# A transformer block with adaLN and routed experts: the merge taken strip by strip, its first loads issued earlier, five buffers in the final sums

## The edit

Four things are changed. The merge's loop goes over 16 strips instead of 8 batches, and strip s is projected in the iteration that turns back strip s - 3 (`LAG`); statistics and normalising stay in pairs of strips, in the odd iterations; the shared FFN strips 3 to 6 start in iterations 11, 13, 15 and 17, and the experts' first two weight splits stand inside the last shared FFN strips. The loads of the merge's first two batches are issued ahead of attention's last two stores instead of behind them. The final sums use five buffers, work in place and store from the buffer they loaded into; the sums on GpSimd begin two blocks earlier (`FIRST_SUM`), and at the end five strips' loads are issued at once, each later one behind a store. Of the preparation of the gated bias's parts, four roundings move from GpSimd to ScalarE.

```diff
--- before.py
+++ after.py
@@ -93,7 +93,8 @@
...
@@ -193,10 +194,12 @@
                 for b in range(2):
                     batch(2 * i + b, b)
             for b in range(2):
-                batch(NB - 2 + b, b, more=False)
+                sp.wait_ge(stored[b], 16)
             for n in range(2):
                 sp.dma_start(kept["xin"][n], x_dram[n]).then_inc(kept_in, 16)
                 sp.dma_start(kept["o"][n], scr["o"].rearrange("n h (r c e) -> n (h r) c e", c=C, e=E)[n]).then_inc(kept_in, 16)
+            for b in range(2):
+                batch(NB - 2 + b, b, more=False)
             sp.wait_ge(kept_in, 16 * (12 + 4))
             for b in range(2):
                 sp.wait_ge(stored[b], NB // 2 * 16)
@@ -247,22 +250,13 @@
             pool.wait_ge(rows_in, 16)
             pool.wait_ge(wo_in, 32)
-            bog, parts = flat(kept["bog"][:, :, :]), kept["bog_parts"]
             for dst, source in ((kept["bog"], bo), (kept["wog"], wo)):
                 nc.gpsimd.tensor_tensor(dst[:, :, :], rows[:, 0, :, :],
                                         source[:, :].unsqueeze(1).to_broadcast([P, NB, E]), ALU.mult).then_inc(bog_p, 1)
-            pool.wait_ge(bog_p, 2)
-            nc.gpsimd.tensor_copy(bog_round[:, :], bog).then_inc(bog_p, 1)
-            pool.wait_ge(bog_p, 3)
+            pool.wait_ge(bog_a, 1)
             nc.gpsimd.tensor_tensor(bog_rest[:, :], bog, bog_round[:, :].bitcast(F32), ALU.subtract).then_inc(bog_p, 1)
-            pool.wait_ge(bog_p, 4)
-            nc.gpsimd.tensor_copy(bog_next[:, :], bog_rest[:, :]).then_inc(bog_p, 1)
-            pool.wait_ge(bog_p, 5)
-            nc.gpsimd.tensor_copy(parts[0:32, :], bog[0:32, :]).then_inc(bog_p, 1)
-            pool.wait_ge(bog_p, 6)
-            nc.gpsimd.tensor_copy(parts[32:64, :], bog_rest[32:64, :]).then_inc(bog_p, 1)
-            pool.wait_ge(bog_p, 7)
+            pool.wait_ge(bog_a, 2)
             nc.gpsimd.tensor_tensor(parts[64:96, :], bog_rest[64:96, :], bog_next[64:96, :].bitcast(F32), ALU.subtract)
         @block.scalar
@@ -345,6 +339,12 @@
                     batch(2 * i + b, b)
             for b in range(2):
                 batch(NB - 2 + b, b, more=b == 0, far=False)
+            act.wait_ge(bog_p, 1)
+            nc.scalar.activation(bog_round[:, :], bog, ACT.Copy).then_inc(bog_a, 1)
+            nc.scalar.activation(parts[0:32, :], bog[0:32, :], ACT.Copy)
+            act.wait_ge(bog_p, 3)
+            nc.scalar.activation(bog_next[:, :], bog_rest[:, :], ACT.Copy).then_inc(bog_a, 1)
+            nc.scalar.activation(parts[32:64, :], bog_rest[32:64, :], ACT.Copy)
         @block.vector
         def _(dve):
@@ -646,8 +646,9 @@
         part = [three(at(14, b, W), SC) for b in range(2)]
         ehid = [three(at(0, b, HC * BT), HC) for b in range(2)]
         y = [three(at(4, b, Q * E), Q) for b in range(RY)]
-        cy = [[three(at(6, 2 * b + k, W), SC) for k in range(2)] for b in range(2)]
-        cout = [three(at(10, b, W), SC) for b in range(2)]
+
+        RC = 5
+        cy = [[three(at(6, 2 * b + k, W), SC) for k in range(2)] for b in range(RC)]
         o_in, x_in, w1_in, b2_in = sems("o_in", 2), sems("x_in", 2), sem("w1_in"), sem("b2_in")
         setup_v, b2_v = sem("setup_v"), sem("b2_v")
@@ -665,9 +666,9 @@
         w_high_a, w_low_v, eup_mm, egelu_a, edown_mm, ebiased_v, y_v, y_sent = (
             sem("w_high_a"), sem("w_low_v"), sem("expert_up_mm"), sem("expert_gelu_a"), sem("expert_down_mm"),
             sem("expert_biased_v"), sem("y_v"), sems("y_sent", RY))
...
@@ -688,11 +689,13 @@
         chunks = lambda u: slice((u % 2) * SC, (u % 2) * SC + SC)
-        MIDDLE = {5: 3, 6: 4, 7: 5, 8: 6}
-        END = {4: (0, 1, 2), 8: (7, 8, 9, 10)}
+
+        LAG = 3
+        UPS = {11: 3, 13: 4, 15: 5, 17: 6}
+        END = {HS + LAG - 1: (0, 1, 2), STRIPS + LAG - 1: (7, 8, 9, 10)}
         AFTER = {3: 11, 10: 12, 17: 13, 24: 14, 31: 15}
-        FIRST_SUM = BLOCKS + 5
+        FIRST_SUM = BLOCKS + 3
         sum_after = {FIRST_SUM + 4 * u: u for u in range(HS)}
         sent_of = lambda j, blocks: (blocks - j + RY - 1) // RY * Q * 16
@@ -722,23 +725,21 @@
                 sp.dma_start(ex[b][:, :, :], slots[m]).then_inc(ex_in[b], 16)
             def load_results(u):
-                b = u % 2
+                b = u % RC
                 if u == 0:
                     sp.wait_ge(shared_v, STRIPS)
                 if u % HS == 0:
                     for j in range(RY):
                         sp.wait_ge(y_sent[j], sent_of(j, (u // HS + 1) * BLOCKS))
-                if u > 1:
-                    sp.wait_ge(sum_p, min(u - 1, HS))
-                    need(sp, sum_v, u - 1 - HS)
+                need(sp, stored[b], 16 * (u // RC))
                 for k in range(2):
                     sp.dma_start(cy[b][k], tokens[k, u // 2, :, chunks(u), :]).then_inc(cy_in[b], 16)
             def store(u):
-                b = u % 2
-                sp.wait_ge(cout_p, min(u + 1, HS))
-                need(sp, cout_v, u + 1 - HS)
-                sp.dma_start(out_dram[u // 2, :, chunks(u), :], cout[b]).then_inc(stored[b], 16)
+                b = u % RC
+                sp.wait_ge(sum_p, min(u + 1, HS))
+                need(sp, sum_v, u + 1 - HS)
+                sp.dma_start(out_dram[u // 2, :, chunks(u), :], cy[b][0]).then_inc(stored[b], 16)
             sp.dma_start(flat(b2[:, :, :]), io["b2"].partition_broadcast(P)).then_inc(b2_in, 16)
             for n in range(2, NB):
@@ -764,13 +765,14 @@
                     load_results(sum_after[m])
                 if m - 3 in sum_after:
                     store(sum_after[m - 3])
+            for u in range(HS, HS + RC):
+                load_results(u)
             for u in range(HS, STRIPS):
-                load_results(u)
-                if u > HS:
-                    store(u - 1)
-            store(STRIPS - 1)
-            for b in range(2):
-                sp.wait_ge(stored[b], STRIPS // 2 * 16)
+                store(u)
+                if u + RC < STRIPS:
+                    load_results(u + RC)
+            for b in range(RC):
+                sp.wait_ge(stored[b], (STRIPS - b + RC - 1) // RC * 16)
         @block.gpsimd
         def _(pool):
@@ -796,17 +798,14 @@
                         y[b][:, q, :], None).then_inc(y_sent[b], 16)
             def sum_up(u):
-                b = u % 2
-                pool.wait_ge(cy_in[b], 32 * (u // 2) + 32)
-                if u > 1:
-                    pool.wait_ge(stored[b], 16 * (u // 2))
-                n = u // 2
-                nc.gpsimd.tensor_tensor(cout[b], cy[b][0], cy[b][1], ALU.add).then_inc(sum_p, 1)
-                pool.wait_ge(sum_p, u + 1)
-                nc.gpsimd.tensor_tensor(cout[b], cout[b], rows[:, 1, n:n + 1, :].to_broadcast([P, SC, E]),
-                                        ALU.mult).then_inc(cgated_p, 1)
+                n, b = u // 2, u % RC
+                both = cy[b][0]
+                pool.wait_ge(cy_in[b], 32 * (u // RC) + 32)
+                nc.gpsimd.tensor_tensor(both, both, cy[b][1], ALU.add).then_inc(both_p, 1)
+                pool.wait_ge(both_p, u + 1)
+                nc.gpsimd.tensor_tensor(both, both, rows[:, 1, n:n + 1, :].to_broadcast([P, SC, E]), ALU.mult).then_inc(cgated_p, 1)
                 pool.wait_ge(cgated_p, u + 1)
-                nc.gpsimd.tensor_tensor(cout[b], cout[b], x1[:, n, chunks(u), :], ALU.add).then_inc(cout_p, 1)
+                nc.gpsimd.tensor_tensor(both, both, x1[:, n, chunks(u), :], ALU.add).then_inc(sum_p, 1)
             pool.wait_ge(slot_v, 1)
             scatter(0, range(2 * TH))
@@ -913,30 +912,27 @@
             for r in range(2):
                 turn_o(r)
-            for n in range(NB + 1):
-                if n < NB:
-                    for r in range(2):
-                        project(2 * n + r)
-                        if n + 1 < NB:
-                            turn_o(2 * n + 2 + r)
-                if n in MIDDLE:
-                    shared_ups(MIDDLE[n])
-                if n > 0:
-                    for r in range(2):
-                        turn_xn(2 * n - 2 + r)
-                    turn_back(2 * n - 2)
-                if n in MIDDLE:
-                    shared_downs(MIDDLE[n])
-                if n > 0:
-                    turn_back(2 * n - 1)
-                if n in END:
-                    first_u, *others = END[n]
+            for s in range(STRIPS + LAG):
+                if s < STRIPS:
+                    project(s)
+                if s >= LAG:
+                    turn_xn(s - LAG)
+                if s + 2 < STRIPS:
+                    turn_o(s + 2)
+                if s in UPS:
+                    shared_ups(UPS[s])
+                if s - 1 in UPS:
+                    shared_downs(UPS[s - 1])
+                if s >= LAG:
+                    turn_back(s - LAG)
+                if s in END:
+                    first_u, *others = END[s]
                     shared_ups(first_u)
```

(102 more changed lines are left out.)

## What the kernel has to compute

```python
mod = (silu(c) @ wmod).reshape(8, 6, 1, 128)
sa, ca, ga, sb, cb, gb = (mod[:, j] for j in range(6))
ga, gb = (sign(g) * maximum(abs(g), 0.25) for g in (ga, gb))
h = layernorm(x) * (1 + ca) + sa
# attention runs over the 16 heads inside each token (softmax over the last axis of a 16x16 table);
# its output is read back as (n, s, e) after the head and token axes were exchanged
x = x + ga * (attention(h) @ Wo.T + bo)
h = layernorm(x) * (1 + cb) + sb
logits = h @ gate_w + gate_b
top_w, top_i = top_k(logits, 2); gw = softmax(top_w)
out = sum over the 2 chosen experts e of gw_e * (gelu(h @ w1[e] + b1[e]) @ w2[e] + b2[e])
shared = gelu(h @ ws1 + bs1) @ ws2 + bs2
return x + gb * (out + shared)
```

## Baseline

| what | value |
|---|---|
| median of 3 runs | 974.16 us (964.4 to 976.8) |
| the profiled execution | 971.48 us, span 969.6 us |
| attention, until VectorE's last operation | 0 to 391.0 us |
| merge, from its first matmul to the router's choice of the first half | 401.7 to 466.2 us |
| merge of the second half, shared FFN and both scatters' start, to the experts' first matmul | 466.2 to 602.7 us |
| expert blocks, to the last result scatter's issue | 602.7 to 934.9 us |
| final sums of the last 8 strips, from their first load | 937.2 to 969.6 us |
| busy over the span | TensorE 84%, VectorE 68%, GpSimd 65%, ScalarE 39% |
| busy in 430 to 445 us, of 15 us | TensorE 9.61, VectorE 6.98, ScalarE 6.01, GpSimd 0 |
| granted TensorE clock | 0.77 in 430 to 445 us, 1.00 in 612 to 780 us |
| DMA in 930 to 970 us | share 0.52, 167 GB/s |

### Its profile

How to read it: one execution, slowest core, us unless ns; L and a number is a source line. 1 busy time by engine, 2 the same in 40 slices (tenths; PEclk the granted TensorE clock), 3 DMA queues, 4 the chain that set the end, 5 groups by cost and what they waited for, 6 DMA issues and landing times.

```text
span 969.6 us, 16093 instructions
## 1 busy us (share of the span) xinstructions
PE 815.3 (84%) x5241; PEld 717.9 (74%) x5241; DVE 661.0 (68%) x1311; ACT 382.1 (39%) x786; POOL 630.7 (65%) x404
## 2 busy tenths in 40 slices
PE   4898999999999995356878787999999979999930
PEld 3787888888888885356466556899998979999830
DVE  4379898989999989254544354466555557777745
ACT  4323324141423100163645532465556436555510
POOL 1979597988879796100067742577777766888850
PEclk9999999999999998587899989999999989999975
DMA  4871010101010000452031121344444254756626
GB/s 166 259 226 25 19 44 1 44 1 43 0 43 22 1 22 1 155 192 97 13 108 50 53 61 34 106 148 133 132 132 151 92 175 149 223 165 214 194 97 198
DMA packets 73436, 96.70 MB, mean 100 GB/s; under 512 B 26432, under 2 KB 47696, under 8 KB 73232
## 3 DMA queue, kind: packets, MB, share of 16 engines
q1 hardware_dynamic: 64272, 77.00, 26.1%
q0 software_dynamic: 9088, 18.76, 5.6%
HBM read 58.20 MB, written 37.52 MB: 99 GB/s over the span
## 4 chain that ended last, share of the span: by engine, by line
PE 21%; POOL 18%; DVE 7%; issue 6%; ACT 3%; DMA 2%; SPq 0%; DVEq 0%; POOLq 0%; ACTq 0%
POOL results_scratch L794 11%; PE ps L878 5%; PE ps L910 4%; POOL slots_scratch L786 4%; PE ps L870 3%; PE ps L859 2%; DMA feed_space<-results_scratch 2%; PE ps L840 2%; PE ps L899 1%; POOL feed_space L809 1%; PE ps L901 1%; PE ps L900 1%; POOL feed_space L806 1%; POOL feed_space L804 1%; DVE feed_x L1072 1%
## 5 line engine op out<-in xcount | busy, mean ns | idle before, releaser
L218 POOL TENSOR_TENSOR attend_qk_prod<-attend_qkv 128x2048 f32<-128x2048 f32 x64 | 235.5, 3707 | 65.6 <-ACT attend_qkv L301 65.6
L552 PE MATMUL ps<-attend_qk_prod,ident 128*128 128x256 f32 x1024 | 229.1, 381 | 0.0
L786 POOL DMA_INDIRECT slots_scratch<-feed_h_rows,feed_slot x128 | 126.0, 984 | 150.2 <-DVE feed_slot L1173 111.8
L552 PEld LDWEIGHTS ps<-attend_qk_prod,ident 128*128 128x128 f32 x1024 | 195.1, 192 | 29.0
L794 POOL DMA_INDIRECT results_scratch<-feed_space,feed_row x156 | 156.0, 1000 | 75.6 <-issue 40.3
L1015 ACT ACTIVATE feed_space<-ps,b 128x256 f32<-128x256 f32 x312 | 123.0, 475 | 146.3 <-PE ps L901 146.1
L899 PE MATMUL ps<-feed_x_high,w_high 128*128 128x256 f32 x312 | 96.4, 309 | 15.3 <-DVE w_low L1189 8.1
L421 DVE TENSOR_REDUCE attend_sums<-attend_pv_prod_dve 128x128 f32<-128x2048 f32 x48 | 107.7, 2269 | 0.0
L414 DVE TENSOR_TENSOR attend_pv_prod_dve<-ps,attend_qkv 128x2048 f32<-128x2048 f32 x48 | 107.1, 2258 | 0.0
L910 PE MATMUL ps<-feed_w,feed_space 128*128 128x128 f32 x768 | 93.8, 276 | 0.0
L910 PEld LDWEIGHTS ps<-feed_w,feed_space 128*128 128x128 f32 x768 | 89.9, 193 | 0.0
(11 more groups left out here) (162 smaller groups left out, 1380.5 us busy)
## 6 DMA issues: line engine op xcount, KB each, us to landing
feed_w<-in_w_parts SPq DMA_DIRECT2D x48, 256.0 KB
slots_scratch<-attend_blank SPq DMA_DIRECT2D x13, 780.0 KB, 10.7
feed_ex<-slots_scratch SPq DMA_DIRECT2D x78, 130.0 KB, 2.9
feed_space<-results_scratch SPq DMA_DIRECT2D x32, 256.0 KB
mod_rows<-in_w_parts SPq DMA_DIRECT2D x30, 256.0 KB, 3.1
attend_x<-in_x SPq DMA_DIRECT2D x8, 512.0 KB, 4.4
o_scratch<-attend_out SPq DMA_DIRECT2D x8, 512.0 KB, 3.4
merged<-in_x SPq DMA_DIRECT2D x8, 512.0 KB, 3.6
```

The source lines that it names most:

```text
L218: nc.gpsimd.tensor_tensor(qk_prod[c % QK_RING][:, :, :, :], q.unsqueeze(3).to_broadcast([P, D, H, H]), kk.unsqueeze(2).to_broadcast([P, D, ...
L552: last = nc.tensor.matmul(score[g][:, j, :], ident[:, :], flat(qk_prod[c % QK_RING][:, d, :, :]), start=d == 0, stop=d == D - 1)
L786: nc.gpsimd.indirect_dma_start(scr["slots"], bass.IndirectOffsetOnAxis(ap=slot[h][:, k, t:t + 1], axis=0), h2_rows[h][:, t, :], None).then ...
```

## A guess before measuring

The prediction took the merge to be bound by a chain hopping between engines, experts by TensorE and GpSimd. Five terms, together minus 29 or 30 us, gave 944 us, range 930 to 959.

## Measured

The kernel now needs 3.8% less time.

The changed kernel takes 935.26 us (median of 4 runs, 932.6 to 936.64) against 972.69 us before (median of 4 runs, 964.4 to 976.8); the ratio is 0.9622, 95% interval 0.9553 to 0.9691. The profiled executions have spans of 934.8 and 969.6 us.

A forecast was written before the change was run, and what follows sets the result against it.

The forecast's parts named there:

- The five terms: Whole kernel: start minus 5, merge halves minus 7 and 6, handover minus 2 and one more, tail minus 8.
- the two merge terms: Merge: strip order shortens the pairs of strips, minus 7 in the first half and minus 6 in the second.
- the handover and tail terms: Handover to experts: minus 2 and one more for GpSimd's earlier sums; final sums at the end: minus 8.
- The start: Gap between attention and merge: with four loads ahead, only the last store's landing is left, minus 5 us.
- The first half of the merge: First four pairs of strips: joins leave the turning back's path, 11 to 12 us a pair, minus 7 us.
- The second half of the merge: Pairs beside shared FFN: gelus and two table loads stay in series on ScalarE, 16 to 17 us, minus 6.
- The handover and the earlier sums: Experts' first weights split inside the shared FFN, minus 2 us; GpSimd's sums start two blocks earlier, one more.
- The tail: Final sums: five buffers keep the queue full, refills wait for stores; 24 to 25 us, minus 8.
- The way to the other side: Normalising delays modulate, merge gains nothing, bandwidth holds tail: minus 10 to 14, about 962 us; chance of within 2%: 0.14.

## Looking back

### Why the prediction was right in its direction and size, and where its terms missed

**Main cause.** The kernel got faster because the merge goes by strips: one strip of 512 tokens per iteration, turned back three strips after its projection, instead of a whole batch of two strips per iteration. With that loop alone, everything else as before, the kernel took 950.08 us instead of 973.0 (ratio 0.9726); with everything but that loop it took 963.93 us (0.9888). The stretch from the merge's first matmul to the experts' first took 201.0 us before and 200.5 with the loop put back, and 174.6 to 179.9 us in all four kernels that go by strips.

**The forecast and the sum.** Forecast were 944 us in a range of 930 to 959; measured were 935.26. The five terms came to 29 or 30 us; the traces show 34.8. The total is close partly by luck, as misses cancelled: the two merge terms together were almost 10 us too small and the start's 1.8, the handover and tail terms 7.0 too large, and 1.5 us came from stages without a term.

**The start, forecast minus 5, measured minus 6.8.** The step was that with four loads issued ahead of attention's last store, instead of behind it, only that store has to land before the merge. It was right: the gap from that store to the merge's first matmul fell from 10.69 to 3.92 us, where the forecast left 5.7.

**The first half of the merge, forecast minus 7, measured minus 10.0.** The step was that the joins (the additions of the projection to x) leave the path of the turning back, and that a pair of strips then takes "11 to 12 us a pair at the mixed clock". At the mixed clock it does: 11.3 us where 0.85 was granted. What was mis-sized is the clock: the two other pairs ran at full clock and took 9.6 us. Before, the three pairs took 13.1, 13.9 and 13.9 us at 0.87, 0.75 and 0.75. The pairs after:

```profile
410.73:420.36 9.63, 7.32 (x64) 6.85 (x63) 5.89 (x28) 5.89 (x14) 0.00 (x0) 1.00 0.50 161
420.36:431.66 11.30, 8.42 (x59) 7.95 (x58) 5.79 (x28) 5.90 (x14) 0.00 (x0) 0.85 0.41 140
431.66:441.30 9.64, 6.76 (x59) 6.28 (x58) 5.79 (x28) 5.89 (x13) 0.00 (x0) 1.00 0.49 163
```

The old order in the otherwise changed kernel, so with the short gap in front, had one pair at nearly the same clock as the second of these:

```profile
423.85:437.74 13.89, 9.62 (x56) 8.90 (x56) 5.97 (x28) 6.01 (x14) 0.00 (x0) 0.75 0.31 114
437.74:450.24 12.50, 8.22 (x56) 7.51 (x56) 5.97 (x28) 6.01 (x14) 0.00 (x0) 0.86 0.41 127
```

At like clock (0.86 and 0.85) the order is worth 12.50 - 11.30 = 1.2 us a pair. The time in which TensorE is idle says the same whatever the clock: 4.3 us in both of these pairs, 2.9 us in the last two of the strip order. The rest of a pair's gain goes with the clock. That the strip order brings the higher clock is argued and not shown by itself: over this stage the four kernels with it were granted 0.82 to 0.91, the two with the old order 0.79 and 0.80, and no run changed the clock alone. The busy time of TensorE in the whole stage fell from 45.07 to 40.79 us for slightly more work, so 4.3 of the 10.0 us are its own work at a higher clock and the rest are idle time.

**The second half of the merge, forecast minus 6, measured minus 12.7.** The step was that ScalarE's gelus and two table loads stay in series and leave "16 to 17 us a pair"; this was the largest miss. A pair takes 15.1 and 14.6 us, where it had been 18.2 and 19.3. First the two pairs before, then the two after:

```profile
500.06:518.25 18.19, 13.94 (x96) 11.20 (x96) 7.25 (x30) 11.23 (x20) 13.75 (x15) 1.00 0.41 133
518.25:537.59 19.34, 14.37 (x88) 10.95 (x88) 7.24 (x30) 10.13 (x18) 13.71 (x17) 0.91 0.14 47
```

```profile
483.16:498.22 15.06, 13.78 (x99) 11.32 (x98) 7.08 (x30) 11.11 (x20) 11.41 (x13) 1.00 0.26 84
498.22:512.84 14.62, 12.90 (x90) 10.44 (x90) 7.17 (x30) 10.14 (x17) 10.23 (x13) 1.00 0.16 51
```

With the old loop in the otherwise changed kernel both pairs took 18.2 us at a granted clock of 1.00, so the order alone is worth 3.1 to 3.6 us a pair here, and the clock plays a part only in the pair of 19.3 us, which was granted 0.91. The two pairs give 7.9 of the 12.7 us. The forecast had no term for the rest: from the last deviation to the router's choice, where the last strips are turned back beside shared strips, the stage fell from 24.7 to 18.6 us, and 1.3 us were lost ahead of the first of these pairs. Before, the chain of a pair held this:

```profile
526.85 3.58 PE ps L878 x32
...
530.52 0.70 DVE feed_space L1108
...
531.25 0.69 DVE feed_x L1111
...
532.74 0.70 DVE feed_x L1072
```

The chain of one pair after the change shows why it is short:

```profile
499.39 2.79 ACT feed_space L981 x7
502.18 0.68 ACT feed_h2T L970
...
502.89 1.19 PE ps L858 x8
...
505.84 0.88 PE ps L869 x2
...
506.78 1.28 ACT L990
...
508.82 2.00 PE ps L869 x4
...
511.55 1.28 ACT L975
...
512.84 0.31 ACT feed_std L975
```

Normalise, modulate, turn back, project, shared FFN with its two table loads of 1.28 us: the shared FFN's second product (3.6 us), its addition to x1 (1.4 us) and the join behind them, which all stood in the chain before, are gone from it. Both table loads did stay in series, as forecast, and so did the gelus between them, in turn with the shared FFN's first product: from the first table load to the deviation it is 6.1 us.

**The handover and the earlier sums, forecast minus 3, measured minus 1.4.** The steps were that the experts' first weights are split inside the shared FFN (2 us) and that GpSimd starts its sums two blocks earlier (1 us). The stretch from the last choice to the experts' first matmul fell by 1.7 us, and by 1.3 to 2.7 in the other kernels with the new loop; the split weights were not run alone. The step on GpSimd's earlier sums brought nothing: the expert stage takes 332.5 us instead of 332.2. In all four kernels with the earlier sums GpSimd did finish closer behind TensorE, 7.6 us instead of 10.0 between the last product with the high weights and the last scatter. But TensorE needed longer to get there: 324.9 us in the changed kernel instead of 322.2, 323.4 and 323.5 in two others with the earlier sums, and 330.4 in the one with the earlier sums and the old loop, against 322.5 with the new loop and the old sums. TensorE's waits for VectorE's weight splits do not settle why: they rose from 8.1 to 12.6 us, but were 11.1 us with the old sums and the new loop too. That the earlier sums cause the longer time was not run alone.

**The tail, forecast minus 8, measured minus 2.6.** The step was that five buffers keep the queue of loads full although each refill waits for a store just issued. The wait was named, but priced at next to nothing. From the first load on, the tail takes 29.9 us where I took 24 to 25: the three stores took 6.1, 3.7 and 3.7 us to land, the first of them behind up to eight loads still in flight, and in that time no load was issued. With the last three strips loaded into free memory, so that no load waits for a store, the kernel took 926.8 us, and the stretch after the last scatter 25.9 us instead of 32.2; from the first load on it was 23.6 us, about what was forecast for five buffers. Five buffers for eight strips were thus worth 2.6 us, and eight 8.8, each by one trace.

**The way to the other side**, that ScalarE's normalising holds up the next strip's modulate and eats the gain, and that bandwidth holds the tail, did not come about: the modulate does wait for the normalising in every pair, but the pair is shorter all the same, and the tail had bandwidth to spare, 248 GB/s against 200.

### What to carry to other kernels

Where a stage has no engine near full and its chain hops between engines, look at what is in the loop only by the order of the program: going by half the unit, with a distance between producer and consumer, took second products, additions and a join out of the chain. It was worth 22.6 us in the two merge stages, where counting what stays in series had suggested 13. When a ring has fewer buffers than the work has strips, its end pays for it: where the issuing queue waits for a store before the next load, price that wait at the landing time under load (3.7 to 6.1 us here), and look first for memory that is free by then. Loads that depend on nothing late belong in front of the last store, not behind it.

### What the runs showed of the hardware

The clock granted to TensorE differed with the order of the program, and the kernel's time with it. In the merge, one program with unchanged work per pair had pairs of 9.64 us at a granted clock of 1.00 (2.4 GHz all the time) and of 11.30 us at 0.85 (part of the time at 1.2 GHz); the old order had 13.89 us at 0.75 and 12.50 at 0.86. TensorE was idle for 2.9 us of a pair in the new order and for 4.3 us in the old. A single idle time does not decide it: TensorE was idle for 2.44 us before 425.04 and for 2.45 us before 436.33, and the 4 us from there on were granted 0.57 the first time and 1.00 the second:

```profile
425.00:429.00 4.00, 3.96 (x20) 3.97 (x21) 0.92 (x4) 0.46 (x1) 0.00 (x0) 0.57 0.01 4
436.30:440.30 4.00, 3.54 (x29) 3.30 (x30) 2.26 (x9) 1.45 (x3) 0.00 (x0) 1.00 0.01 2
```

A stage that is bound by latency can so gain more from a better order than its chain at the old clock says; how much, these runs do not let one forecast.

GpSimd's sums slow VectorE. VectorE's weight split takes 0.69 us by itself. In the changed kernel eight of the splits started during GpSimd's multiplication of a sum; each took 1.68 to 1.76 us and ended 0.53 to 0.55 us after it, and no other split after GpSimd's first sum took longer than by itself. In the kernel before there were seven such meetings. TensorE waits for the late split:

```profile
797.20 1.42 POOL L806 TENSOR_TENSOR feed_space<-feed_space,mod_rows 128x512 f32<-128x512 f32 x1
797.40 1.75 DVE L1183 TENSOR_TENSOR w_low<-feed_w,w_high 128x512 fp32r<-128x512 f32 x1
...
800.05 0.35 PE L898 MATMUL ps<-feed_x_high,w_high 128*128 128x256 f32 x1 [0.95 <-DVE w_low L1183]
```

The Trainium skill, page "SBUF — State Buffer", section "SBUF: two separate sides", states that a VectorE operation with two inputs in SBUF and a GpSimd operation that reads SBUF take one shared pair of ports in turn, each for a whole instruction. The trace agrees in the main: the split has two such inputs and ends 1.06 us late, 0.53 us after the GpSimd operation it met, where a whole split by itself takes 0.69.

The DMA engines moved 248 GB/s over the last 25.9 us, in the kernel in which no load waits for a store, against 200 GB/s in the changed kernel; the same loads took longer each there (a median of 4.4 us from issue to landing for the first ten and 5.0 us for the last six, instead of 3.6) and the whole was shorter.
